# Moving fill-in work: twelve bias additions of GpSimd in the first stage, the preparation of two sequences and one load in the attention stage

### What is the reference?

```python
    x = L0_attn_a_x
    x = x + _L0_attn_a_ref(_layernorm(x, axis=-1), ...)      # h = x Win; 4 x (sconv, FFN); h Wout + bout
    x = x + _L0_ffn_ref(_layernorm(x, axis=-1), ...)         # (w * (su @ sv)); silu(a) * b
    x = x + _L0_attn_b_ref(_layernorm(x, axis=-1), ...)      # q, k, v, rmsnorm, alibi softmax, Wo
    x = x + _L0_ffn_ref(_layernorm(x, axis=-1), ...)
    return x

    # end of _L0_attn_a_ref
        h = layernorm(h, lnl_w, lnl_b)
        return jnp.einsum('bld,vd->blv', h, Wout) + bout
```

### What does the change do?

It does three things. The twelve additions of the output bias for blocks 1 to 3 (`bout s t` with s > 0) no longer wait until the four normed rows of block 0 are written; for the scheduler they now come after `xadd 0 1`. In `UNIT_STEPS` the places `rows` and `set1` stand later on PE and ACT, and `rows` later on DVE. On SP the place `set0` stands before `sets1` (saves of prepared parts), and in it the load `lx` before the load `qf`.

```diff
             for t in range(TPB):
-                o.add(("bout", s, t), "pool", 1.27, [("fold", 5, 0), ("row", s, t), ("w1", 0, t) if lead else ("frow", 0, TPB - 1)], 6)
+                o.add(("bout", s, t), "pool", 1.27, [("fold", 5, 0), ("row", s, t), ("w1", 0, t) if lead else ("xadd", 0, 1)], 6)
@@
                     wait_stack_row(pool, a, b)
-                    if a:
-
-                        pool.wait_ge(row_done, TPB)
                     pool.tensor_tensor(x[:, t, :], x[:, t, :], bout_sb[:], ALU.add).then_inc(stk_pool[a], 1)
@@
         UNIT_STEPS = {
-            "pe": "sc0 sc1 sc2 qkv1 qkv7 sc3 qkv6 pT0 qkv5 pT1 qkv2 qkv4 at0 rows pT2 pT3 qkv3 set1 outa0 qT0 at1 outa1 kT0 qT1 "
+            "pe": "sc0 sc1 sc2 qkv1 qkv7 sc3 qkv6 pT0 qkv5 pT1 qkv2 qkv4 at0 pT2 pT3 qkv3 rows outa0 set1 qT0 at1 outa1 kT0 qT1 "
                   "out0 out1",
-            "dve": "bias0 bias1 rsum0 bias2 rsum1 bias3 wait0 rsum2 u2 u3 pTlo0 c22 pTlo1 c11 rsum3 set0 u4 c21 rows oTlo0 pTlo2 c12 "
-                   "pTlo3 wait1 oTlo1 set1 qTlo0 qTlo1 kTlo0 oadd0 vlo0 oadd1",
-            "act": "set0 exp0 exp1 exp2 prcopy0 pThi0 exp3 pThi1 sqr5 sqr2 oThi0 rows pThi2 sqr4 pThi3 set1 wait1 sqr3 ksc0 oThi1 "
+            "dve": "bias0 bias1 rsum0 bias2 rsum1 bias3 wait0 rsum2 u2 u3 pTlo0 c22 pTlo1 c11 rsum3 set0 u4 c21 oTlo0 pTlo2 c12 "
+                   "rows pTlo3 wait1 oTlo1 set1 qTlo0 qTlo1 kTlo0 oadd0 vlo0 oadd1",
+            "act": "set0 exp0 exp1 exp2 prcopy0 pThi0 exp3 pThi1 sqr5 sqr2 oThi0 pThi2 sqr4 pThi3 rows wait1 sqr3 ksc0 set1 oThi1 "
                    "qThi0 qThi1 kThi0 vhi0",
-            "sp": "sets0 sets1 set0",
+            "sp": "sets0 set0 sets1",
         }
@@
             if engine == "sp" and where == "set0":
                 if b == BATCH - 2 and g + 1 < KVH:
                     steps += [("lqw", g + 1, j) for j in range(7)] + [("lwo", g + 1, 0)]
+                if u + 3 < UNITS and u + 3 not in range(SEQS1, BATCH):
+                    steps.append(("lx", u + 3, 0))
                 if g and later_g < KVH and b == 1:
                     steps.append(("qf", later_g, 0))
-                if u + 3 < UNITS and u + 3 not in range(SEQS1, BATCH):
-                    steps.append(("lx", u + 3, 0))
```

### What did one profiled run look like?

One profiled execution on the slowest core, in us unless ns is written; L12 is line 12 of the kernel. 1 busy time (PEld: TensorE's weight loads), 2 busy tenths in 40 slices (PEclk: granted clock), 3 DMA queues, 4 the chain that ended last, 5 costly groups with the idle time before them and its releaser, 6 DMA issues.

```text
span 2402.9 us, 41023 instructions
## 1 busy us (share of the span) xinstructions
PE 2351.6 (98%) x12810; PEld 2029.4 (84%) x12810; DVE 1590.5 (66%) x3897; ACT 1204.9 (50%) x3788; POOL 836.9 (35%) x1332
## 2 busy tenths in 40 slices
PE   6899999999999999999999999999999999999999
PEld 4577777888889899999999999999999978888887
DVE  7666665534267777777777777777777776565553
ACT  6533332323246666666666666666666662232221
POOL 4440253211034345445444455444444440011000
PEclk7899999999999999999999999999999999999999
DMA  4324558987931534544546345454452315565554
GB/s 127 119 105 171 206 208 279 341 339 275 365 119 62 224 134 165 215 152 169 211 152 235 126 165 215 152 187 193 157 230 93 115 53 202 197 219 191 190 188 158
DMA packets 92629, 444.87 MB, mean 185 GB/s; under 512 B 10168, under 2 KB 17336, under 8 KB 72704
## 3 DMA queue, kind: packets, MB, share of 16 engines
q1 hardware_dynamic: 91056, 440.78, 49.5%
q10 hardware_dynamic: 1360, 1.46, 0.2%
HBM read 342.59 MB, written 99.61 MB: 184 GB/s over the span
## 4 chain that ended last, share of the span: by engine, by line
PE 92%; DMA 2%; DVE 2%; ACT 1%; issue 1%; POOL 1%; SPq 0%; DVEq 0%; ACTq 0%; POOLq 0%
PE psum L800 78%; PE psum L2669 4%; PE psum L2645 2%; DMA weff_s<-short_st 1%; PE psum L2663 1%; PE psum L1814 1%; PE psum L1835 1%; PE psum L2664 1%; PE psum L1847 1%; PE psum L2636 1%; PE psum L1805 1%; POOL srstd L1202 0%; DMA short_raw<-in_lr_short 0%; PE psum L1700 0%; DMA stage<-in_wqkv 0%
## 5 line engine op out<-in xcount | busy, mean ns | idle before, releaser
L800 PE MATMUL psum<-qw,xs 128*128 128x384 f32 x2688 | 548.1, 346 | 1.2 <-DVE su L2501 0.7
L800 PEld LDWEIGHTS psum<-qw,xs 128*128 128x128 f32 x2688 | 457.3, 188 | 2.1 <-issue 0.9
L2474 POOL TENSOR_SCALAR prob<-prob,rsum 128x128 f32<-128x128 f32 (+1 forms) x512 | 229.9, 462 | 513.3 <-DVE rsum L2577 513.3
L2411 ACT ACTIVATE prob<-biased,nmax 128x256 f32<-128x256 f32 (+1 forms) x512 | 227.2, 446 | 151.1 <-DVE nmax L2567 147.8
L2585 DVE TENSOR_TENSOR oT_l<-psum,oT_h 128x512 fp32r<-128x512 f32 x128 | 88.5, 691 | 194.6 <-ACT oT_h L2423 194.6
L800 PE MATMUL psum<-wo_h,oT_h 128*128 128x512 f32 x512 | 208.5, 407 | 1.8 <-issue 1.7
L800 PE MATMUL psum<-wo_l,oT_h 128*128 128x512 f32 x512 | 203.2, 397 | 0.0
L800 PE MATMUL psum<-wo_h,oT_l 128*128 128x512 f32 x512 | 202.2, 395 | 0.0
L2357 ACT ACTIVATE squares<-cc 128x128 f32<-128x128 f32 x512 | 154.3, 305 | 41.9 <-DVE cc L2504 31.2
L2418 ACT ACTIVATE pT_h<-psum 128x384 fp32r<-128x384 f32 x256 | 125.1, 489 | 74.4 <-PE psum L2669 72.0
L2435 POOL TENSOR_TENSOR rr<-ss,mneg_half 128x6 f32<-128x6 f32 (+1 forms) x128 | 150.1, 1173 | 10.7
(11 more groups left out here) (339 smaller groups left out, 5934.0 us busy)
## 6 DMA issues: line engine op xcount, KB each, us to landing
xs<-weff_x SPq DMA_DIRECT2D x62, 1792.0 KB, 7.9
wgu<-weff_gu SPq DMA_DIRECT2D x42, 1024.0 KB, 7.5
qw<-weff_q SPq DMA_DIRECT2D x56, 768.0 KB, 7.8
weff_q<-q_parts SPq DMA_DIRECT2D x84, 384.0 KB, 2.5
wD<-weff_dn SPq DMA_DIRECT2D x56, 512.0 KB, 4.7
wS<-weff_s SPq DMA_DIRECT2D x28, 1024.0 KB, 6.8
wdn<-weff_dn SPq DMA_DIRECT2D x42, 512.0 KB, 4.1
weff_gu<-wgu SPq DMA_DIRECT2D x14, 1024.0 KB, 4.2
```

Source lines behind the costliest of these rows:

```text
L800: ins = pe.matmul(out_ap, stat[a], mov[b], start=start and n == 0, stop=stop and n == last)
L2411: act.activation(prob[:, b, lo:hi], biased[:, b % 2, lo:hi], ACT.Exp, bias=nmax[:, b, t:t + 1], scale=-1.0, accum_out=esum[:, b, t:t + 1]) ...
L2474: pool.tensor_scalar(prob[:, b, lo:hi], prob[:, b, lo:hi], rsum[:, b, t:t + 1], 1.0, ALU.mult, ALU.mult).then_inc(prob_done, 1)
```

### How fast was the old version?

| | |
|---|---|
| time, median of 3 | 2403.52 us (2393.4 to 2404.23) |
| profiled execution, its own time | 2404.23 us |
| its span, first to last instruction | 2402.9 us |
| mean granted clock of TensorE | 0.986 of full speed |
| TensorE matmul busy | 2351.6 us (98%), 12810 instructions |
| VectorE / ScalarE / GpSimd busy | 66% / 50% / 35% |
| chain that ended last | PE 92%, DMA 2%, DVE 2%, ACT 1%, issue 1%, POOL 1% |

### Did it help?

The kernel now needs 0.83% more time.

| | before | after |
|---|---|---|
| time, median (range), same session | 2402.31 us (2393.4 to 2404.23) | 2420.5 us (2417.81 to 2422.97) |
| ratio to before, 95% interval | | 1.0083 (1.0055 to 1.011) |
| span of the profiled execution | 2402.9 us | 2418.1 us |
| TensorE matmul busy | 2351.6 us | 2356.0 us |

The account below looks back on a forecast made before the run. The prediction took TensorE to bound the kernel nearly everywhere. Bias additions -0.8 to 0 us, units 2 to 5 0 us and the xs load 0.5 us saved summed to about -1 us: 2402.5 us, range 2393 to 2408 us.

Parts of the forecast that it names:

- The earlier load of xs can save the 0.5 us: Attention stage, loads of xs: issuing the load earlier can save the 0.5 us that TensorE waits for one.
- TensorE is busy for 98% of the span and waits almost nowhere: Whole kernel: TensorE bounds it nearly everywhere; from 120 us on only single waits of 1.9 us or less interrupt it.
- the later transposes and copies in units 2 to 5 cost nothing: Attention stage, units 2 to 5: later transposes and copies find TensorE with work queued and no wait they end; 0 us.
- the bias additions give -0.8 to 0 us: First stage: at most one addition fits before ln_var; srstd comes at most about 1.3 us earlier, TensorE returns only 0.8 us.
- The way to slower that the prediction named: Two additions ahead of ln_var delay 2.5 us, low clock some 4 us, new waits in four units; 2416 us; slower: 5%.

### Why was the prediction wrong: the row load carries a wait, and the raw weight load was put behind it?

**The main cause.** The forecast was 2402.5 us, in a range of 2393 to 2408 us, and 2420.5 us was measured. (The 64 units of the attention stage come in groups of eight, counted from 0; "units 2" are the third ones of groups 1 to 6.) The change issues the raw weights of the next group behind a load of rows, on the same engine, SyncE. The row load waits for TensorE to finish a projection, so the raw weights were issued at 888.21 us instead of 866.98 us in the first of six groups (19.9 us late against the row load ahead of them), ScalarE stood still for 5.74 us before their first split, and the exponentials behind that split, the normalisation on GpSimd and the transposes on TensorE came late. Done alone in the kernel before, this swap took it to a ratio of 1.0052 (1.0033 to 1.007) and lengthened the units by 12.97 us, in six steps of 1.5 to 2.7 us. With the raw load put back ahead and all else as changed, 3.97 of 14.73 us were left in the units, and the ratio was 1.0029 (1.0014 to 1.0044) where the full change had 1.0083 (1.0055 to 1.011).

**"The earlier load of xs can save the 0.5 us" is the step that failed.** (`xs` holds the rows that the row load brings.) It priced what the moved load gains and put at nothing what comes to stand behind it. In the trace of before, SyncE waited 495.5 us in all between 720 and 1960 us in front of its row loads (26 times, up to 20.0 us):

```profile
SPq L2288 <- PE psum L800: 495.5, 26, 20.0
```

Such an instruction is a gate, and whatever is ordered behind it starts as late as the gate opens. The 0.5 us was not gained either: the kernel after still has a wait of 0.4 us for a load of `xs`. In the trace of before it stands here:

```profile
691.99 2.35 PE L800 MATMUL psum<-qw,xs 128*128 128x384 f32 x12 [0.49 <-DMA xs<-weff_x]
```

That is the projection of unit 1. By the program its row load stands ahead of all places that the change touches, so the moved loads could not end this wait. The Trainium skill says, on the page "Trainium Architecture — The Big Picture", section "What's actually on the chip", that each engine has its own instruction stream and that engines synchronize only through semaphores; the trace agrees as far as it shows the order on one engine: the raw load, which needs nothing of that projection, was issued at 888.21 us, right behind the row load ahead of it (868.00 us and 20.16 us, the wait included, make 888.16).

**That TensorE is busy for 98% of the span and waits almost nowhere was true and misled.** It describes the order of before. The order held because each feeder had a little room: ScalarE had 2.14 us between the first split and the exponential that TensorE needs. A wait of 5.74 us uses up this room and what there is behind it, and 2.50 us reached the unit. So similar sums of waits cost unequally. With the raw load put back, ScalarE waited 36.5 us in twelve waits for saves: the nine of 2.10 to 3.12 us cost nothing, those of 3.48, 3.60 and 4.91 us cost 0.25, 0.35 and 1.84 us. With the saves put back instead, it waited 30.2 us in six waits for the raw weights, 4.78 to 5.36 us each, and units 2 lost 11.67 us, 1.58 to 2.35 us each. The room in all was thus about 3 us, an estimate from these waits. The Trainium skill advises, on the page "DMA: Bandwidth & Descriptors", section "Rules for kernel authors", to issue a DMA early and to wait for its semaphore late. Here the trace agrees: issued some 20 us earlier in its unit, the same load cost ScalarE no wait in groups 1 to 6.

**That the later transposes and copies in units 2 to 5 cost nothing was a little off.** The term of 0 us measured 1.4 to 1.6 us. With all of SyncE's order put back, the units were still 1.41 us longer than before, and TensorE had two waits of 0.8 and 0.9 us for ScalarE's copies of the moved transposes, which now stand right ahead of the transposes of the next unit's queries, and two of 1.1 us together for `pT_l`. All four are absent before.

**That the bias additions give -0.8 to 0 us: the reason failed, the size is open.** The prediction let one of the twelve in ahead of the norms of block 0 and held that this leaves the chain to the first FFN matmul alone. In the kernel after, one ran at 109.15 us, even before stack 0 had been added, and delayed nothing. But the additions behind the norms' last step on GpSimd no longer waited for VectorE to finish normalising block 0, and ran beside it. With the early additions alone in the kernel before, the last two of the four normalisations took 2.81 us together instead of 1.00 us, and TensorE waited 3.7 us instead of 1.92 us at the transposes that follow: the chain was 1.8 us late there. The removed wait had kept the two engines' work apart; why VectorE is slower beside GpSimd is not shown by these runs. The 0.8 us that TensorE waits for `srstd` from 120 us on was not given back: it is 0.8 us in the kernel after and with the early additions alone. Whether the 1.8 us reach the end is not shown: the early additions alone took a ratio of 1.0006 (0.9994 to 1.0017), which excludes a gain over 0.06% or 1.4 us and a loss over 0.17% or 4 us.

**The way to slower that the prediction named was another one.** It let two additions get ahead of the norms of block 0 and delay the chain by 2.5 us, kept TensorE longer at its low clock and added waits in four units. This ended at 2416 us, near the measured 2420.5 us, but by another mechanism, and all that is slower had a chance of 5%. Unit 1 of the kernel after started at 707.92 us and that of before at 708.06 us, so the first stage adds nothing to the profiled difference. The chain of the first stage was delayed, by 1.8 us and not 2.5 us, but behind VectorE and not ahead of the norms, and no longer low clock followed: from 120 to 125 and from 125 to 130 us the granted clock was 0.66 and 1.00, where before it was 0.50 and 0.69. The waits it put on units 2 to 5, 1 to 2 us in each of four, were 1.5 us in sum. The range up to 2408 us was built from the spread of the times before and from terms of 1 us; the cause lay outside both.

**The sum.** Of the 14.73 us that the units lengthened, 12.11 us is the raw load (units 2), 1.45 us the saves behind the row load (units 4), 1.51 us the moved transposes and copies and -0.34 us the rest. What the timed ratio leaves above that, some 5 us of the 20 us that 1.0083 stands for, lies within its interval (13 to 26 us) and is not assigned. All five kernels with the early bias additions were timed 1.1 to 5.2 us above what their units had lengthened, and the one without them 0.5 us below. Each of these lies within its interval, so a cost of the early additions of some 2 us would fit these figures, and is not shown.

### What carries over to other kernels?

Before an instruction is moved ahead of another on an engine that issues DMAs, look up what the moved one waits for, and then what now stands behind that wait: a load that is never late itself can make the next one 20 us late. Ask of each thing behind it how much room its reader has, not how much the reader waits in sum: single waits longer than the room reach the bounding engine, many short ones hardly do. Before a wait is removed, ask what it kept from running at the same time: here the freed additions ran beside a step on the path to TensorE and made it 1.8 us longer. When a change moves several things, line up a marker that occurs once in each iteration in both traces; the places of the steps name the cause before any experiment does.

### What did the runs show of the hardware that was not expected?

The first stage of the same program differs by microseconds between executions. Unit 1 started at 708.1 us in the profile of before and at 704.2 us in the run with the raw load moved alone, whose program for that stage is the same; the granted clock of TensorE in the first 120 us was 0.81 in the one and 0.84 in the other. From there on, units that nothing had changed took the same time within 0.1 us over hundreds of microseconds.

VectorE's normalisation of a 128x512 row tile took 0.53 to 0.55 us before, with GpSimd idle or at operations on 128x2 and 128x4 values, and 1.41 and 1.48 us in the kernel after while GpSimd added the bias to tiles of the same shape; GpSimd's additions took 1.31 us each there on average (6.53 us for five) and 1.24 us each before (4.95 us for four).
